# Ids of the first group through TensorE, two tables looked up in fp32, weights split in the second group

## The edit

- Group 0's ids are loaded once, ten rows on ten partitions, cast to floats, and spread to 128 partitions by one small PE product per table into the two `ps_m` banks, which DVE then compares. Before, two broadcast loads of 256 KB and 1024 KB brought them.
- Tables 8 and 9 are loaded first. Group 0 looks them up unsplit, with fp32 products; their high and low parts are made later, in four halves at the end of the products and in the first gram products of group 0.
- DVE makes three one-hot matrices of group 0 before it begins to split tables 0 to 7.
- The six weight parts move to group 1 and go through the one bank `ps_m[1]`: ACT works on one at every second one-hot product, DVE on one after each of the matrices 3 to 7, the sixth in the gram products.

```diff
...
+LATE_TABLES = 2
+N_SPLIT = N_ONEHOT - LATE_TABLES
...
+def table_of(q, i):
+
+    return (N_SPLIT + i) % N_ONEHOT if q == 0 else first_table(q) + i
...
-        def weight_bank(n):
+
+        N_LATE = 2 * LATE_TABLES + len(WEIGHT_PARTS)
+
+        def late_table(n):
+
+            table, part = N_SPLIT + n // 2, table_halves[n % 2]
+            return (ps_m[1][0:OH_PARTS, :], table_raw[:, table, part], table_high[:, table, part],
+                    table_low[:, table, part])
+
...
-                if i == EARLY_TABLES:
-                    sp.dma_start(*group_ids(0, EARLY_IDS, N_ONEHOT)).then_inc(group_ids_loaded, 16)
-                src = tables[ONEHOT_TABLES[i]].rearrange("(p k) d -> p (k d)", k=OH_ROWS)
+                table = table_of(0, i)
+                src = tables[ONEHOT_TABLES[table]].rearrange("(p k) d -> p (k d)", k=OH_ROWS)
                 for p in (slice(0, LOAD_PARTS), slice(LOAD_PARTS, OH_PARTS)):
-                    sp.dma_start(table_raw[p, i, :], src[p, :]).then_inc(table_loaded[i], 16)
+                    sp.dma_start(table_raw[p, table, :], src[p, :]).then_inc(table_loaded[table], 16)
...
+            def spread_ids(i):
+
+                table = table_of(0, i)
+                nc.tensor.matmul(ps_m[i % 2][:, 0:GCOLS], ident_r[:, table:table + 1].to_broadcast([N_ONEHOT, 128]),
+                                 ids_cast[:, :], start=True, stop=True).then_inc(ids_spread, 1)
...
-                    pe.wait_ge(table_low_made, 2 * (i + 1))
+                    if i < LATE_TABLES:
+                        pe.wait_ge(table_loaded[table], 32)
+                    else:
+                        pe.wait_ge(table_high_made, table + 1)
+                        pe.wait_ge(table_low_made, 2 * (table + 1))
...
+                    dims = slice(k * DIM, (k + 1) * DIM)
+                    if q == 0 and i < LATE_TABLES:
+                        last = nc.tensor.matmul(onehot_rows(q, i, 1), table_raw[:, table, dims], rows[:, k, :].bitcast(fp32),
+                                                start=(k == 0), stop=(k == OH_ROWS - 1))
+                        continue
...
+                if q == 0 and i + 3 < ONEHOTS[0]:
+
+                    pe.wait_ge(onehot_made, n + 2)
+                    spread_ids(i + 3)
...
+            pe.wait_ge(ids_casted, 1)
+            pe.wait_ge(setup_done, 3)
+            for i in range(2):
+                spread_ids(i)
             pe.wait_ge(ident_ready, 2)
-            pe.wait_ge(setup_done, 2)
+            pe.wait_ge(onehot_made, 1)
+            spread_ids(2)
...
+                if q == 0:
+                    dve.wait_ge(ids_spread, i + 1)
+                    ids_at, rows_at = ps_m[i % 2][:, 0:GCOLS], row_id[:, :]
                 else:
-                    dve.wait_ge(group_ids_loaded, 16 * (q + 1))
-                dve.wait_ge(rows_placed, 1 if q == 0 else 2)
+                    dve.wait_ge(group_ids_loaded, 16 * q)
+                    dve.wait_ge(rows_placed, 1)
+                    ids_at, rows_at = ids_by_table[:, table_of(q, i), :], ps_rows
...
                 nc.vector.tensor_tensor(
-                    onehot[:, n % ONEHOT_BUFS, :, :],
-                    ids_by_table[:, first_table(q) + i, :].unsqueeze(1).to_broadcast(shape),
-                    ps_rows.unsqueeze(2).to_broadcast(shape), ALU.is_equal).then_inc(onehot_made, 1)
+                    onehot[:, n % ONEHOT_BUFS, :, :], ids_at.unsqueeze(1).to_broadcast(shape),
+                    rows_at.unsqueeze(2).to_broadcast(shape), ALU.is_equal).then_inc(onehot_made, 1)
...
+            def split_late_table(n):
+                dve.wait_ge(late_high_made, n + 1)
+                bank, _, high, low = late_table(n)
+                nc.vector.tensor_sub(low, bank, high.bitcast(fp32)).then_inc(late_low_made, 1)
+
...
-            for i in range(N_ONEHOT):
+                dve.wait_ge(late_high_made, 2 * LATE_TABLES + n + 1)
+                bank, _, high, low = late_weights(n)
+                nc.vector.tensor_sub(low, bank, high.bitcast(fp32)).then_inc(late_low_made, 1)
+
...
+            dve.wait_ge(row_ids_made, 1)
+            nc.vector.tensor_copy(row_id[:, :], row_id_int[:, :]).then_inc(row_ids_cast, 1)
+            nc.vector.memset(x1[96:128, 0:PAIR_KT, :], 1.0).then_inc(setup_done, 1)
+            nc.vector.memset(ones[:, :], 1.0).then_inc(setup_done, 1)
+            dve.wait_ge(ident_ready, 2)
+            nc.vector.tensor_copy(ident_r[:, :], ident[0:N_ONEHOT, 0:N_ONEHOT]).then_inc(setup_done, 1)
+            dve.wait_ge(first_ids_loaded, 16)
+            nc.vector.tensor_copy(ids_cast[:, :], ids_by_table[0:N_ONEHOT, 0, :]).then_inc(ids_casted, 1)
+            dve.wait_ge(row_ids_cast, 1)
+
+            make_onehots(0, 0, LATE_TABLES + 1)
+            for i in range(N_SPLIT):
+                split_table(i)
+                if LATE_TABLES + 1 + i < N_ONEHOT:
+                    make_onehot(0, LATE_TABLES + 1 + i)
 
             for q in range(GROUPS):
-                if q > 0:
-                    make_onehots(q, ONEHOT_BUFS, ONEHOTS[q])
+                if q == 0:
+
+                    nc.vector.tensor_copy(ps_rows, row_id_int[:, :]).then_inc(rows_placed, 1)
+                    split_late_table(0)
+                    split_late_table(1)
                 else:
-                    split_weights(0)
+                    for i in range(ONEHOT_BUFS, ONEHOTS[q]):
+                        make_onehot(q, i)
+                        if q == 1 and i - ONEHOT_BUFS < len(WEIGHT_PARTS) - 1:
+                            split_weights(i - ONEHOT_BUFS)
...
+                if q == 0:
+                    split_late_table(2)
+                elif q == 1:
+                    split_weights(len(WEIGHT_PARTS) - 1)
...
                     split_x1(q - 1)
-                else:
-                    split_weights(1)
-                    split_weights(2)
...
-                    if q == 0 and m == 0:
-                        split_weights(3)
                 if q == 0:
-                    split_weights(4)
-                    split_weights(5)
-
-                    dve.wait_ge(weights_low_made, len(WEIGHT_PARTS))
-                    nc.vector.tensor_copy(ps_rows, row_id_int[:, :]).then_inc(rows_placed, 1)
+                    split_late_table(3)
...
-            act.dma_start(*group_ids(0, 0, EARLY_IDS)).then_inc(early_ids_loaded, 16)
+            act.dma_start(ids_by_table[0:N_ONEHOT, 0, :], ids_t[0:1, :].rearrange("o (i s) -> (o i) s", i=N_ONEHOT))\
+                .then_inc(first_ids_loaded, 16)
...
-            for i in range(EARLY_TABLES):
-                split_table(i)
-
...
+            def split_late(n, bank, raw, high, _):
+                if n == 0:
 
                     act.wait_ge(onehot_made, ONEHOTS[0])
                 else:
-                    act.wait_ge(weights_low_made, n - 1)
-                nc.scalar.activation(weight_bank(n), raw[:, k, :], ACT.Copy)
-                nc.scalar.activation(high[:, k, :], raw[:, k, :], ACT.Copy)\
-                    .then_inc(weights_high_made, 1)
+                    act.wait_ge(late_low_made, n)
+                nc.scalar.activation(bank, raw, ACT.Copy)
+                nc.scalar.activation(high, raw, ACT.Copy).then_inc(late_high_made, 1)
+
+            def split_late_table(n):
+
+                act.wait_ge(onehot_used, n // 2 + 1)
+                split_late(n, *late_table(n))
+
+            def split_weights(n):
+                act.wait_ge(weights_loaded[WEIGHT_PARTS[n][0]], 16)
+                split_late(2 * LATE_TABLES + n, *late_weights(n))
...
                 for i in range(ONEHOTS[q]):
-                    if q == 0 and EARLY_TABLES + i < N_ONEHOT:
-                        split_table(EARLY_TABLES + i)
+                    if q == 0 and i < N_SPLIT:
+                        split_table(i)
                     if q == 0 and i == N_ONEHOT - 1:
-                        split_weights(0)
-                        split_weights(1)
+                        split_late_table(0)
+                        split_late_table(1)
+                    if q == 1 and i % 2 == 0:
+                        split_weights(i // 2)
                     if i % 2 == 1 or i == ONEHOTS[q] - 1:
                         copy_products(q, i // 2)
                     for k in batches_after(q, i):
@@ -893,12 +959,13 @@
                         split_x1(q - 1)
                     copy_gram(q, 0, c)
                     if q == 0 and c == 0:
-                        split_weights(2)
+                        split_late_table(2)
+                    if q == 1 and c == 0:
+                        split_weights(len(WEIGHT_PARTS) - 1)
                 if q == LAST:
                     continue
                 if q == 0:
-                    for n in range(3, len(WEIGHT_PARTS)):
-                        split_weights(n)
+                    split_late_table(3)
...
```

More of the change, by code:

```diff
@@ L36 @@
 ONEHOT_BUFS = 3
-EARLY_TABLES = 3
-EARLY_IDS = 2
+LATE_TABLES = 2
+N_SPLIT = N_ONEHOT - LATE_TABLES
```

(90 more changed lines are left out.)

## The computation

```python
e = jnp.stack([tbl_0[ids[:, 0]], ..., tbl_25[ids[:, 25]]], axis=1)
combined = jnp.concatenate([dense[:, None, :], e], axis=1)          # 2048 x 27 x 128
interactions = jnp.einsum('bfd,bgd->bfg', combined, combined)
z = interactions[:, iu, ju]                                         # 351 pairs
h = jnp.concatenate([z, dense], axis=1)
h = jnp.maximum(h @ W_top1 + b_top1, 0.0)                           # 479 x 512
h = jnp.maximum(h @ W_top2 + b_top2, 0.0)                           # 512 x 256
y = h @ W_top3
```

## Baseline

| | |
|---|---|
| time, median of 3 (lowest to highest) | 377.7 us (377.7 to 377.76) |
| the profiled execution: its own time; its span | 379.8 us; 377.6 us |
| PE busy | 348.2 us, 92% of the span |
| DVE busy | 238.3 us, 63% |
| ACT busy | 158.8 us, 42% |
| GpSimd (POOL) busy | 254.7 us, 67% |
| PE busy in 0 to 48 us; 48 to 75 us; 75 to 105 us | 25.9; 24.3; 29.7 us |
| granted PE clock, share of full speed, 16 to 31.6 us; in the other stretches to 120 us | 0.89; 1.00 |

### Its profile

How to read it: one execution, slowest core, us unless ns; L and a number is a source line. 1 busy time by engine, 2 the same in 40 slices (tenths; PEclk the granted TensorE clock), 3 DMA queues, 4 the chain that set the end, 5 groups by cost and what they waited for, 6 DMA issues and landing times.

```text
span 377.6 us, 7583 instructions
## 1 busy us (share of the span) xinstructions
PE 348.2 (92%) x3152; PEld 344.1 (91%) x3152; DVE 238.3 (63%) x207; ACT 158.8 (42%) x270; POOL 254.7 (67%) x277
## 2 busy tenths in 40 slices
PE   0557797999999999999999999999999999999997
PEld 0556687999999999999999999999999999999986
DVE  3599839882499436981499346963599148945321
ACT  2666965234352344225253344334333425235411
POOL 4777777757775777757774777777777777775210
PEclk9989999999999999999999999999999999999999
DMA  8999545535533642425433542544443542547010
GB/s 178 282 250 278 165 146 102 103 95 172 102 75 93 190 94 71 96 69 182 97 68 91 193 90 66 101 132 137 99 89 98 176 94 69 111 107 213 23 23 1
DMA packets 60501, 45.50 MB, mean 120 GB/s; under 512 B 47468, under 2 KB 52782, under 8 KB 59444
## 3 DMA queue, kind: packets, MB, share of 16 engines
q1 hardware_dynamic: 50733, 27.12, 28.3%
q0 software_dynamic: 8768, 17.45, 18.2%
q10 hardware_dynamic: 967, 0.46, 0.9%
HBM read 39.61 MB, written 5.20 MB: 119 GB/s over the span
## 4 chain that ended last, share of the span: by engine, by line
PE 83%; DMA 6%; issue 3%; DVE 3%; POOL 2%; SPq 2%; ACT 1%; DVEq 0%; ACTq 0%
PE ps_g L442 34%; PE ps_g L486 21%; PE ps_t L455 7%; PE ps_m L505 5%; PE ps_m L506 5%; PE ps_m L507 5%; DMA ids_by_table<-in_ids_t_dram 4%; PE ps_g L500 2%; POOL emb L407 2%; DMA emb<-in_tbl_dram,ids_all 2%; DVE table_low L718 1%; PE ps_t L559 1%; PE ps_g L568 1%; PE ps_m L559 1%; DMA gram_dram<-gram 1%
## 5 line engine op out<-in xcount | busy, mean ns | idle before, releaser
L407 POOL DMA_INDIRECT emb<-in_tbl_dram,ids_all x264 | 250.2, 948 | 94.9 <-issue 77.4
L658 DVE TENSOR_TENSOR onehot<-ids_by_table,ps_m 128x2048 fp32r<-128x2048 int32 x76 | 169.5, 2280 | 23.0 <-ACT h L878 13.1
L442 PE MATMUL ps_g<-onehot,table_high 125*128 125x256 f32 x608 | 149.5, 288 | 21.9 <-DVE table_low L718 18.2
L442 PE MATMUL ps_g<-onehot,table_low 125*128 125x256 f32 x608 | 145.4, 282 | 0.0
L442 PEld LDWEIGHTS ps_g<-onehot,table_high 125*128 125x128 f32 x608 | 116.7, 192 | 23.5 <-issue 22.0
L442 PEld LDWEIGHTS ps_g<-onehot,table_low 125*128 125x128 f32 x608 | 116.7, 192 | 0.0
L486 PE MATMUL ps_g<-featT 128*104 128x104 f32 x960 | 91.0, 255 | 2.8 <-ACT gram L852 1.6
L486 PEld LDWEIGHTS ps_g<-featT 128*104 128x104 f32 x960 | 89.5, 172 | 3.9 <-ACT gram L852 1.8
L852 ACT ACTIVATE gram<-ps_g 104x832 f32<-104x832 f32 x60 | 51.7, 863 | 41.1 <-PE ps_g L486 37.5
L806 ACT ACTIVATE featT<-ps_g 128x512 f32<-128x512 f32 (+1 forms) x40 | 23.0, 576 | 69.7 <-PE ps_g L442 68.5
L455 PE MATMUL ps_t<-ident,emb 128*128 128x128 f32 x264 | 40.8, 273 | 0.7 <-DVE featT L670 0.4
(11 more groups left out here) (62 smaller groups left out, 253.2 us busy)
## 6 DMA issues: line engine op xcount, KB each, us to landing
gram_dram<-gram SPq DMA_DIRECT2D x60, 84.5 KB
ids_by_table<-in_ids_t_dram SPq DMA_DIRECT2D x4, 1152.0 KB
table_raw<-in_tbl_dram SPq DMA_DIRECT2D x10, 448.0 KB
emb<-in_tbl_dram,ids_all POOLq DMA_INDIRECT x264
ids_by_table<-in_ids_t_dram SPq DMA_DIRECT2D x3, 1280.0 KB
ids_by_table<-in_ids_t_dram SPq DMA_DIRECT2D x1, 1024.0 KB
w_raw<-in_W_top_dram SPq DMA_DIRECT2D x1, 1024.0 KB, 28.1
w_last<-in_W_top_dram SPq DMA_DIRECT2D x1, 1024.0 KB, 6.6
```

What stands on the lines that cost most here:

```text
L407: pool.indirect_dma_start(out=emb[:, slot, k, :], out_offset=None, in_=tables[GATHERED_TABLES[f]][:, :], in_offset=bass.IndirectOffsetOnAx ...
L442: last = nc.tensor.matmul(onehot_rows(q, i, 1), part[:, table, k * DIM:(k + 1) * DIM], onehot[0:OH_PARTS, n % ONEHOT_BUFS, k, :], start=(k ...
L658: nc.vector.tensor_tensor(onehot[:, n % ONEHOT_BUFS, :, :], ids_by_table[:, first_table(q) + i, :].unsqueeze(1).to_broadcast(shape), ps_ro ...
```

## Expected

DVE sets the pace before about 46 us, PE from 65 us on. 377.7 - 5.4 (group 0) + 7.7 (group 1 waits) + 0.5 (clock) = 380.5 us, range 376.5 to 383.0.

## On the chip

Slower: a run takes 2.4% more time than it did.

The changed kernel takes 386.79 us (median of four, 385.12 to 387.63), the kernel before 377.7 us (377.6 to 377.76): a ratio of 1.0235, 95% interval 1.0198 to 1.0273, or 9.1 us more. The two profiled executions, 379.8 and 387.63 us, lie 2.1 and 0.8 us above their medians, so the traces differ by 7.9 us of span (377.6 and 385.5) and not by 9.1.

What follows compares the result with a forecast made beforehand.

Steps and rivals of the forecast that it cites:

- Slower was forecast: Whole kernel: slower than before, chance 0.73, against 0.18 for faster and 0.09 for within 0.2%.
- the first group win 5.4 us: Group 0: last split at about 38.2 us instead of 43.86, 5.7 us earlier; ACT's late halves give back a few tenths.
- group 1 lose 7.7 us: Group 1: matrices wait for weight parts; part five 4.8 us, part four about 2.2, parts two and three about 0.7.
- 2.2 and 4.8 us: Group 1: PE idle about 2.2 us through weight part four and 4.8 us through part five, which follows product eight.
- the term for the clock: PE's clock fell after an idle stretch in group 0, so a slower product or two was likely: half a us.

## Afterwards

### Why the direction was right and the size wrong

The kernel became slower because the weight parts were put among the one-hot products of group 1. There PE needs a matrix from DVE; DVE makes it only after a weight part; ACT prepares that part only behind copies that wait for PE. The whole change took 386.79 us, 1.0235 of the kernel before. With the weight parts back in group 0, through both banks in turn, and the rest as changed, the kernel took 377.36 us, 0.998 of the kernel before; with only the move made, 389.05 us, 1.0299 of it.

- **Slower was forecast, and for this reason: right.** The forecast let the first group win 5.4 us and group 1 lose 7.7 us in waits of PE. The traces have the first gram 5.95 us earlier and PE waiting for 7.5 us, 1.9 and 4.8 us of it before the eighth and the ninth product, where 2.2 and 4.8 us had been worked out from the order of ACT's program and the durations of its steps.
- **It is the order, not the work.** With ACT's first five parts moved forward in its program, one to each of the first five products, and every instruction kept, PE's waits fell to 1.0 us and the time to 378.33 us, 0.9994 of before.
- **Wrong: the term for the clock, half a us.** Behind PE's wait of 4.8 us the granted clock was 0.61 of full speed in the 7 us that follow, that is mostly at 1.2 and not at 2.4 GHz: the next product took 3.76 us, where the same product took 2.14 us at full clock when PE was kept busy with idle products in the wait. The clock also fell in group 0, where PE waits 2.15 us for ACT's copy of a gram: the second half of a gram (32 instructions) took 4.79 instead of 3.18 us. The forecast had no term for that place at all. Together that is 4.1 us in the traces, where half a us was forecast. With idle products in these waits the granted clock stayed at 1.00, and about 3.4 us were won (383.23 us, 1.0144 of before, against 1.0235). The Trainium skill, page "TensorE: Matmul & The Clock Gate", section "HAM oscillation — how this bites in real kernels", describes such waits between short pieces of work, after which the next piece begins slow; the trace agrees, with 3.76 us against 2.14.
- **Wrong: products next to a wait were priced as if they ran back to back.** The forecast had no term for them. Beside the waits (7.5 us) and the slow clock (about 2.5 us of group 1), 1.1 us of the 11.1 us went to products that begin or end alone: 2.16 and 2.17 us at a granted clock of 1.00, where 1.83 had been read from products in a row.
- **Not foreseen: the addresses.** Two new small tensors moved the one-hot matrices by 96 bytes, and most later products went from 1.83 to 1.87 us. The kernel before with that shift alone took 379.49 us, 1.0037 of before: 1.5 us. From the first gram of group 1 to the end, the traces show 1.2 us.
- **The gain is smaller than the trace of before made it.** That execution was itself 2.1 us slower than its median; two other traces with the same first group (the move alone, the shift alone) have their first gram at 47.44 and 47.43 us, not at 48.14. With the weight parts in group 0 and the old addresses the change wins 2.4 us (375.65 us, 0.9933 of before), not 5.4. In that kernel's trace the first gram comes 5.1 us earlier than in the trace of before; 0.9 us of it is lost to the weight parts behind that gram and 1.6 us to the half gram at the slow clock, so that group 1 begins 2.55 us earlier.

In sum: 377.7 - 5.4 + 7.7 + 0.5 was 380.5 us. With what the two traces and the shift show, the terms are -5.95 for the start, +1.6 for the half gram, +7.5 for the waits, +2.5 for the slow clock behind them, +1.1 for products that stand alone, and +1.2 for the later groups: 7.95 us, which is the 7.9 us between the traces. The medians lie 9.1 us apart, since the traced execution of before was 2.1 us above its median and that of the changed kernel 0.8 us.

### What to carry to other kernels

When two engines hand a side job back and forth inside a stretch that a third one bounds, follow each engine's program order before counting its free time: ACT was busy for 41% of the span, yet its place in line decided. Price a wait of PE at its length and then at what the clock and the lone products behind it cost; here 7.5 us of waits cost 11.1 us. And look at what new tensors do to the addresses of old ones: here, allocating them behind the old ones took the time from 0.998 to 0.993 of the kernel before.

### What was not expected of the hardware

- A shift of 96 bytes per partition slowed most one-hot products of 16 matmuls from 1.83 to 1.87 us. The matrices began at byte 204,672 of a partition and then at 204,768, the first a multiple of 128, the second of 32 only. The Trainium skill, page "SBUF — State Buffer", section "Operand start alignment", says of its own rule that it is about legality and not speed, and that its measurements timed nothing; here both places are legal and the time differs by 2%. Of what these products read, the tables kept their place and the one-hot matrices moved, so the matrices are the likely cause; they were not moved alone.
- Whether the clock falls in group 0 could not be told from the length of the wait. Three kernels have the same instructions on PE there, half a gram behind a wait for ACT; these are rows of PE's timeline of the kernel before, of the kernel before with only the weight parts moved, and of the changed kernel:

```profile
62.42 3.18 PE L486 MATMUL ps_g<-featT 128*104 128x104 f32 x32 [1.63 <-ACT gram L852]
```

```profile
61.55 3.18 PE L486 MATMUL ps_g<-featT 128*104 128x104 f32 x32 [2.11 <-ACT gram L840]
```

```profile
56.40 4.79 PE L532 MATMUL ps_g<-featT 128*104 128x104 f32 x32 [2.15 <-ACT gram L918]
```

  In the half gram the granted clock is 1.00 behind 1.63 and 2.11 us of waiting, and 0.64 behind 2.15 us. One and the same kernel also differs from execution to execution: with ACT's parts moved forward in its program, five executions with a mean granted clock of 0.999 or 1.000 have a median of 377.05 us, five with 0.995 one of 379.3 us. How long that wait was in each of them is not on record, and what decides is open.
